# Small loads moved to SyncE behind x, tanh issued later, and the first heads' query steps done by halves

**Trace summary.** One profiled execution on the slowest core, in us unless ns is written; L12 is line 12 of the kernel. 1 busy time (PEld: TensorE's weight loads), 2 busy tenths in 40 slices (PEclk: granted clock), 3 DMA queues, 4 the chain that ended last, 5 costly groups with the idle time before them and its releaser, 6 DMA issues.

```text
span 196.7 us, 2878 instructions; the slowest of 8 cores (193.1 to 196.7 us)
## 1 busy us (share of the span) xinstructions
PE 155.0 (79%) x1040; PEld 110.0 (56%) x1040; DVE 154.6 (79%) x243; ACT 110.4 (56%) x142; POOL 115.6 (59%) x107
## 2 busy tenths in 40 slices
PE   0078599569896799998059978979989946999994
PEld 0033394246642444445038966959868725888993
DVE  0088979999999925999897796597998889989353
ACT  2016227673435474104984999786195798707760
POOL 1001795019995369995469779598667904167800
PEclk9999879858998579988657996999999975699999
DMA  5899997794850895079708996967999570001032
GB/s 125 157 315 302 313 346 257 178 272 147 302 172 0 186 391 172 0 250 355 255 0 290 312 308 237 338 264 245 313 302 341 237 280 7 3 0 30 27 99 66
DMA packets 8781, 40.29 MB, mean 205 GB/s; under 512 B 1346, under 2 KB 3522, under 8 KB 5056
## 3 DMA queue, kind: packets, MB, share of 16 engines
q1 hardware_dynamic: 8336, 40.05, 63.9%
q10 hardware_dynamic: 432, 0.07, 0.2%
HBM read 37.49 MB, written 1.05 MB: 196 GB/s over the span
## 4 chain that ended last, share of the span: by engine, by line
PE 37%; DVE 28%; DMA 12%; ACT 12%; issue 5%; POOL 3%; SPq 1%; DVEq 0%; POOLq 0%
PE work L1318 13%; DVE am L796 10%; PE work L1287 8%; DMA raw<-in_wgu 7%; ACT wT L620 6%; DMA xl<-in_x 5%; PE work L1231 4%; PE work L1215 3%; POOL stage L536 2%; PE work L1227 2%; PE work L1224 2%; DVE region L1043 2%; DVE region L1016 2%; DVE region L883 2%; DVE M L878 1%
## 5 line engine op out<-in xcount | busy, mean ns | idle before, releaser
L796 DVE TENSOR_REDUCE am<-raw 128x2 f32<-128x2050 f32 (+2 forms) x28 | 67.1, 2396 | 2.2 <-DMA raw<-in_wgu 1.1
L536 POOL TENSOR_SCALAR stage<-raw,rw 128x1024 int8<-128x1024 f32 x43 | 48.4, 1141 | 26.5 <-DVE rw L819 26.4
L620 ACT ACTIVATE wT<-slots 128x2048 bf16<-128x2048 int8 (+1 forms) x22 | 39.7, 1839 | 19.7 <-PE slots L1157 16.8
L1287 PE MATMUL work<-region,wT 128*128 128x256 bf16 (+1 forms) x352 | 43.3, 283 | 1.4 <-ACT region L757 1.0
L1287 PEld LDWEIGHTS work<-region,wT 128*128 128x128 bf16 (+1 forms) x352 | 35.5, 102 | 7.7 <-ACT region L757 1.8
L1318 PE MATMUL work<-region 128*128 128x128 bf16 x352 | 26.1, 233 | 1.7 <-ACT region L770 1.7
L1318 PEld LDWEIGHTS work<-region 128*128 128x128 bf16 x352 | 23.0, 105 | 5.0 <-ACT region L770 2.4
L1175 PE MATMUL work<-region,const 128*128 128x512 f32 x28 | 16.3, 732 | 11.8 <-DVE region L840 11.8
L663 ACT ACTIVATE region<-work 128x512 f32<-128x512 f32 x18 | 10.5, 596 | 20.6 <-PE work L1175 15.4
L540 POOL TENSOR_SCALAR stage<-raw,rw 128x2560 int8<-128x2560 f32 x6 | 14.4, 2398 | 9.8 <-DVE rw L822 8.8
L1157 PE MATMUL slots<-ident,stage 128*128 128x128 f32 x86 | 14.9, 299 | 6.2 <-POOL stage L536 6.0
(11 more groups left out here) (115 smaller groups left out, 232.9 us busy)
## 6 DMA issues: line engine op xcount, KB each, us to landing
raw<-in_wgu SPq DMA_DIRECT2D x21, 1024.0 KB, 8.6
raw<-in_wd SPq DMA_DIRECT2D x6, 1376.0 KB, 7.9
region<-in_wd SPq DMA_DIRECT2D x2, 1376.0 KB, 10.3
region<-in_ctx SPq DMA_DIRECT2D x2, 512.0 KB, 9.6
xl<-in_x SPq DMA_DIRECT2D x2, 512.0 KB, 10.5
region<-region SPq DMA_DIRECT2D x4, 256.0 KB, 4.0
out<-xl SPq DMA_DIRECT2D x7, 128.0 KB, 1.9
region<-in_w_rms SPq DMA_DIRECT2D x1, 512.0 KB, 6.9
```

The costliest lines, as they stand in the source:

```text
L536: pool.tensor_scalar(to[:, g * D:(g + 1) * D], raw_gu(u)[:, g, :], rw[:, u, g:g + 1], QMAX, ALU.mult, ALU.mult).then_inc(rounded_by_pool, 1)
L620: act.activation(wT[:, u % WT_SLOTS].rearrange("p g (b e) n -> p (g b) e n", e=QUAD)[:, 0:blocks], slot_bytes(at, 0, blocks), ACT.Copy).th ...
L796: dve.tensor_reduce(am[:, u, 0:n], src, AX_X, ALU.max, apply_absolute_value=True).then_inc(row_max_done, 1)
L1287: mm = pe.matmul(bank[0:n, g * L:(g + 1) * L], w, qT[:, k, :], start=(k == 0), stop=(k == NK - 1))
```

**Starting point.**

| what | us |
|---|---|
| time, median of 3 runs (lowest, highest) | 198.44 (197.78, 198.45) |
| the profiled execution, its time | 198.49 |
| its span, slowest core (all cores) | 196.7 (193.1 to 196.7) |
| busy: TensorE matmul, VectorE | 155.0, 154.6 |
| busy: GpSimd, ScalarE | 115.6, 110.4 |
| share of the chain that ended last: TensorE, VectorE, DMA, ScalarE | 37%, 28%, 12%, 12% |
| 8 first spectra of keys on TensorE: start, length | 11.12, 6.44 |
| 32 first correlation matmuls on TensorE: start, length | 23.25, 5.37 |
| tanh on ScalarE: start, length, idle before | 21.33, 0.20, 1.57 |

**Reference program.**

```python
def reference(x, ctx_4096, g_xattn, g_ffn, L0_ffn_rmsnorm_weight, L0_ffn_Wg, L0_ffn_Wu, L0_ffn_Wd):
    # attention by autocorrelation, H = 8 heads, L = 256 positions, D = 1024
    def _autocorrelation(Q, K, V):
        ...
        qf = jnp.fft.fft(q, axis=2)
        kf = jnp.fft.fft(k, axis=2)
        corr = jnp.fft.ifft(qf * jnp.conj(kf), axis=2).real
        topk = int(C * np.log(L))                       # 11
        w, idx = jax.lax.top_k(corr.transpose(0, 1, 3, 2), topk)
        w = jax.nn.softmax(w, axis=-1)
        for i in range(topk):                           # held values at the end: min(idx + pos, L - 1)
            g = jnp.minimum(idx[:, :, None, :, i] + pos, L - 1)
            out = out + w[:, :, None, :, i] * jnp.take_along_axis(v, g, axis=2)
    ...
    # feed-forward: rms norm, 8-bit rounding of tokens and of weight rows, silu(gate) * up, down
        q, s = _quant_act(x)
        Wgq, wsg = _quant_w(Wg)                         # rows' maxima / 127, then rounded
        ...
        h = jax.nn.silu(gate) * up
        q2, s2 = _quant_act(h)
        out = jnp.einsum('ti,di->td', q2, Wdq) * s2 * wsd.T
    ...
    x = x + jnp.tanh(g_xattn[0]) * _L0_xattn_ref(_layernorm(x, axis=-1), ctx_4096, ctx_4096)
    x = x + jnp.tanh(g_ffn[0]) * _L0_ffn_ref(_layernorm(x, axis=-1), L0_ffn_rmsnorm_weight, L0_ffn_Wg, L0_ffn_Wu, L0_ffn_Wd)
    return x
```

**Modification.** The identity's load goes from ScalarE's queue to SyncE's, behind x; the two gate values' loads go to SyncE's queue behind the last swap of held values. Tanh stands on ScalarE behind `weights(5)` instead of ahead of `weights(1)`. For the first heads, the query folds, spectra, products and correlations go odd half first, and the products are four operations of 512 columns instead of two of 1024. The mean and variance of each token tile follow its own statistics.

```diff
--- before.py
+++ after.py
@@ -488,6 +488,7 @@
             sp.dma_start(const[:, 0:C_FWDU], io["fwd"]).then_inc(fwd_in, 16)
             for t in range(NT):
                 sp.dma_start(xl[:, t, :], io["x"][:, t, :]).then_inc(x_in[t], 16)
+            sp.dma_start(ident[:, :], io["ident"]).then_inc(const_in, 16)
             sp.wait_ge(ctx_in[0], 16)
             load(0)
             sp.wait_ge(x_in[0], 16)
@@ -503,6 +504,8 @@
             for u in range(5, RMS_LOAD):
                 load(u)
             swap_held(1)
+            for n, name in enumerate(("g_x", "g_f")):
+                sp.dma_start(gates[:, n:n + 1], io[name].partition_broadcast(P)).then_inc(gate_in, 16)
 
             sp.wait_ge(mask_done, 2 * HEADS)
             sp.dma_start(w_rms, io["w_rms"].partition_broadcast(P)).then_inc(rms_in, 16)
@@ -551,7 +554,7 @@
                     if reader == "q":
                         pool.wait_ge(queries_done, 4)
 
-                    full(pool, reader, 0, 1)
+                    full(pool, reader, 0, 0 if reader == "q" else 1)
                     pool.tensor_tensor(dst[:, 0, :], src[:, 0, :], src[:, 1, :], ALU.add).then_inc(fold_done[1], 1)
                     pool.tensor_tensor(dst[:, 1, :], src[:, 0, :], src[:, 1, :], ALU.subtract).then_inc(fold_done[1], 1)
 
@@ -704,14 +707,8 @@
                     for i in range(2):
                         empty(WS[h][:, i, :], "wf", h, i)
 
-            act.dma_start(ident[:, :], io["ident"]).then_inc(const_in, 16)
-            for n, name in enumerate(("g_x", "g_f")):
-                act.dma_start(gates[:, n:n + 1], io[name].partition_broadcast(P)).then_inc(gate_in, 16)
             keys(0)
             normalise_second()
-            act.wait_ge(const_in, 32)
-            act.wait_ge(gate_in, 32)
-            act.activation(tanhs[:, :], gates[:, :], ACT.Tanh).then_inc(gate_done, 1)
             weights(1)
             odd(0)
             keys(1)
@@ -727,6 +724,8 @@
             weights(4)
             exponents(1)
             weights(5)
+            act.wait_ge(gate_in, 32)
+            act.activation(tanhs[:, :], gates[:, :], ACT.Tanh).then_inc(gate_done, 1)
             normalise_weights(1)
             weight_spectra(1, 0)
             weight_spectra(1, 1)
@@ -840,25 +839,33 @@
                 dve.tensor_tensor(dst[:, n, :], src[:, 0, :], src[:, 1, :],
                                   (ALU.add, ALU.subtract)[n]).then_inc(fold_done[0], 1)
 
-            def products(h):
-
-                if h == 1:
-
-                    full(dve, "corr", 0, 0)
+            def first_products():
+
+                for i in (1, 0):
+                    queries = full(dve, "q", 0, i)
+                    for n in range(2):
+                        wait_emptied(dve, ("k", "ks")[n], 0, i)
+                        dve.tensor_tensor(PT[:, n, i], queries, KS[0][:, n, i], ALU.mult).then_inc(products_done, 1)
+                dve.wait_ge(products_done, 4)
                 for i in range(2):
-                    full(dve, "q", h, i)
-                b = work_use("q", h, 0)[0]
+                    dve.sem_inc(freed("q", 0, i), 1)
+
+            def second_products():
+
+
+                full(dve, "corr", 0, 0)
+                for i in range(2):
+                    full(dve, "q", 1, i)
+                b = work_use("q", 1, 0)[0]
                 queries = work[:, b:b + 2, :]
-                for n in range(2):
-                    if (n, h) == (1, 1):
-                        dve.wait_ge(k_swapped, 32)
-                    else:
-                        for i in range(2):
-                            wait_emptied(dve, ("k", "ks")[n], h, i)
-                    dve.tensor_tensor(PT[:, n], queries, KS[h][:, n], ALU.mult).then_inc(products_done, 1)
-                dve.wait_ge(products_done, 2 * (h + 1))
                 for i in range(2):
-                    dve.sem_inc(freed("q", h, i), 1)
+                    wait_emptied(dve, "k", 1, i)
+                dve.tensor_tensor(PT[:, 0], queries, KS[1][:, 0], ALU.mult).then_inc(products_done, 1)
+                dve.wait_ge(k_swapped, 32)
+                dve.tensor_tensor(PT[:, 1], queries, KS[1][:, 1], ALU.mult).then_inc(products_done, 1)
+                dve.wait_ge(products_done, 6)
+                for i in range(2):
+                    dve.sem_inc(freed("q", 1, i), 1)
 
             def correlations(h):
                 even = heads(full(dve, "corr", h, 0))
@@ -933,8 +940,7 @@
                 dve.wait_ge(x_in[t], 16)
                 for c in range(2):
                     dve.bn_stats(bn[:, 0, t, c, :], xl[:, t, c * HALF:(c + 1) * HALF]).then_inc(stats_done, 1)
-            dve.wait_ge(stats_done, 4)
-            for t in range(NT):
+                dve.wait_ge(stats_done, 2 * (t + 1))
                 dve.bn_aggr(mv[:, t, :], bn[:, 0, t, :, :]).then_inc(mean_done, 1)
             dve.wait_ge(mean_done, 2)
             dve.tensor_scalar(veps, mv[:, :, 1], LN_EPS, None, ALU.add).then_inc(var_done, 1)
@@ -946,16 +952,16 @@
                 dve.tensor_scalar(qn[:, t, :], xl[:, t, 0:HALF], rstd[:, t:t + 1], nmr[:, t:t + 1], ALU.mult,
                                   ALU.add).then_inc(queries_done, 1)
             dve.wait_ge(queries_done, 2)
-            for n in range(2):
+            for n in (1, 0):
                 fold(qf, qn, n)
             dve.wait_ge(floors_set, 2)
             weights(1)
-            products(0)
+            first_products()
             weights(3)
             correlations(0)
             largest(0)
             keep(0)
-            products(1)
+            second_products()
             weights(7)
             weighted(0)
             correlations(1)
@@ -1170,8 +1176,8 @@
                         mm.then_inc(slot_full, 1)
                 done[0] = max(end, done[0])
 
-            def spectrum(name, first, src, h):
-                for i in range(2):
+            def spectrum(name, first, src, h, order=(0, 1)):
+                for i in order:
                     filled(pe.matmul(use(name, h, i), table(first, i), src[:, i, :], start=True, stop=True), name, h, i)
 
             def spectra(h):
@@ -1182,8 +1188,14 @@
                     spectrum("ks", C_FWDS, kf, h)
                 else:
                     held(0)
-                pe.wait_ge(fold_done[h], 4)
-                spectrum("q", C_FWD, qf, h)
+                if h == 0:
+                    pe.wait_ge(fold_done[h], 3)
+                    spectrum("q", C_FWD, qf, h, (1,))
+                    pe.wait_ge(fold_done[h], 4)
+                    spectrum("q", C_FWD, qf, h, (0,))
+                else:
+                    pe.wait_ge(fold_done[h], 4)
+                    spectrum("q", C_FWD, qf, h)
 
             def held(h):
 
@@ -1191,8 +1203,9 @@
                 spectrum("u", C_FWDU, last, h)
 
             def correlations(h):
-                pe.wait_ge(products_done, 2 * (h + 1))
                 for eo in (1, 0):
+
+                    pe.wait_ge(products_done, 6 if h else 2 if eo else 4)
                     bank = heads(use("corr", h, eo))
                     for n in range(HEADS):
                         for kind in range(2):
```

**Forecast.** VectorE and the loads were taken to bound the first 30 us together. The third block's landing gains 0.1 to 0.2 us, all else is absorbed: 198.44 less 0.2 gives 198.2 us, range 197.2 to 199.2 us.

**Outcome.** New time over old: 0.9905, so faster.

The changed kernel took 196.75 us (median of 8 runs, 195.68 to 197.52) against 198.56 us (median of 8 runs, 197.43 to 204.14) for the kernel before on the same chip. The ratio is 0.9905 with a 95% interval of 0.9877 to 0.9932, a gain of 1.9 us. The profiled execution took 196.82 us.

A forecast was written before the change was run, and what follows sets the result against it.

The forecast's parts named there:

- that landing gains only the gates' part, 0.1 to 0.2 us: Third weight block's landing: the identity, now behind x, stays ahead of it, so only moving the gate loads gains 0.1-0.2 us.
- The price of the small loads: Start of the kernel: all packets of ScalarE's queue took 0.2% of 16 engines' span, about 0.4 us of 196.7.
- the volume ahead of the third block: SyncE's queue: the identity still goes ahead of the third weight block, so its landing gains only 0.1 to 0.2 us.
- Either way the 0.94 us wait absorbs it: First products: up to 0.4 us more as halves vanishes in VectorE's 0.94 us wait for the third weight block.
- the correlations' early start is worth nothing: First heads: TensorE transposes the first weights before the correlations, and these wait for GpSimd until 22.97 us; no gain.
- The longer half products: First products on VectorE: four operations of 512 columns take up to 2.76 us instead of 2.36, 0.4 more.
- had long been ready before too: First correlations: the odd products were ready well before 22.97 us in the old kernel too, so earlier ones gain nothing.
- the chain still enters VectorE at the third weight block: First 30 us: the chain of waits enters VectorE from the third weight block, in flight from 13.17 us for 13.44 us.
- Tanh fits into idle time: ScalarE before 63.31 us, idle 2.41 us for the inverse sums: tanh's 0.2 us fits, provided the gates have landed.
- The feared late landing of the gates: Gates behind weight blocks hold ScalarE and the second weights past 63.31 us: about 199.6 us; slower overall had chance 0.12.
- up to 0.4 us sooner: Start: x, and with it norm, queries and products, may come up to 0.4 us sooner without ScalarE's queue loads.
- What is gained by 30 us reached the end unchanged: After the first correlations' sum at 29.05 us, VectorE carries the chain to about 65 us.

**Why the prediction was wrong.**

The prediction said 198.2 us, within 197.2 to 199.2. Measured were 196.75 us, ratio 0.9905 (0.9877 to 0.9932).

**The main cause** is that the first heads' products and the weight stream both start sooner, by two parts of the change whose gains about add up. The larger is the order of the first heads' work: TensorE's first query spectra start after one fold of VectorE's instead of two and the products take them by halves, which ends VectorE's wait for them. With that alone, all loads in their old place, the mean span of the cores at the lower clock fell by 1.1 us (ratio 0.9953, 0.9891 to 1.0015), and the search for the largest lags started 0.9 us sooner. The other part is that small loads no longer run on ScalarE's queue beside the first inputs. With the loads moved and everything whole that mean span fell by 0.6 us (ratio 0.9947, 0.9897 to 0.9996), and the search started only 0.2 us sooner, as VectorE now waited for the spectra on more cores. With both parts the ratio was 0.9905, and the search started 1.2 and 1.55 us sooner in two executions. In four executions with all three loads moved, one of them with whole products, one with everything whole, x was there at 9.96 to 10.20 us in the mean over the cores, in two with all three in their old place at 10.65 and 10.71. On the slowest core the row maxima of the third weight block started 1.63 us sooner (25.01 against 26.64), and the span was 1.7 us shorter. With the gate loads alone put back, now first on that queue, the ratio to the kernel before was 1.0033 (0.9978 to 1.0089), with the identity alone put back 0.9896 (0.9830 to 0.9961).

**The step that failed first: "that landing gains only the gates' part, 0.1 to 0.2 us".** The price of the small loads was taken from the busy share of their packets (0.2% of 16 engines' span, 0.4 us). Between the slowest cores the third block was there 1.63 us sooner; in the mean over the cores it was issued 0.8 us sooner (11.30 against 12.09) and x was there 0.75 us sooner. So the packets' busy time does not price what they do to the loads beside them. Their own time from issue to landing does not price it either: on core 1 before the two gate loads took 8.6 and 10.4 us for 0.5 KB each and the identity 9.1 us for 64 KB, but the identity took 9.1 us behind x as well, and put back alone it cost nothing that could be measured; the gate loads, issued at 50.8 and 51.5 us instead, still took 6.1 and 6.8 us. Only moving the loads showed it.

The Trainium skill, page "DMA: Bandwidth & Descriptors", section "Queues, rings and completion order", says that each DMA engine takes turns between the queue rows it has work for, a packet at a time. The direction agrees with the landings here: the context came at 6.38 us in the mean with the second queue in use and at 4.79 without. The Trainium skill, page "DMA: Bandwidth & Descriptors", section "Specifications", puts 512 bytes as the least size for line rate, and says that smaller pieces are read, modified and written. The gates' pieces have 4 bytes, but no run here separates the two reasons.

**Its second half: the volume ahead of the third block.** The prediction counted the bytes ahead of the third block, which the change leaves the same. But that block waits for its issue first: SyncE sends the second weight block and all behind it only when x's first tile is there. On the slowest core x was there 1.78 us sooner and the third block was sent 1.92 us sooner, at 11.25 instead of 13.17 us; its own time in flight grew by 0.30 us.

**"Either way the 0.94 us wait absorbs it", and "the correlations' early start is worth nothing".** This failed too, and with it the prediction put the larger part of the gain at nothing. The wait for the third block existed on core 1 before, the only one looked at, and on no other core of that execution. The longer half products were priced too high: they cost 0.12 us, not up to 0.4. On four of eight cores VectorE waited 1.3 to 1.5 us for the query spectra, after TensorE had stood idle for 4.3 to 5.1 us; on core 0 (4.94 us idle) its granted clock fell to 0.50, and four matmuls took 3.65 us instead of the 1.98 us at 1.00. With only the loads moved it was so on six of eight, core 1 among them. The halves removed the wait on all. That the odd products "had long been ready before too" was a misreading: on core 1 the two whole products ended at 22.97 us (20.61 and 2.36), just when the transposes started, and on four other cores the correlations waited 0.9 to 1.0 us for them.

**What held.** On the slowest core the chain still enters VectorE at the third weight block, with a wait of 0.79 us. Tanh fits into idle time (0.19 us at 59.16, the weights' wait for VectorE is 2.32 us). The feared late landing of the gates did not come: on core 0 they were there by 58.3 us (51.45 and 6.8), and tanh stood at 59.16. The gain from x, "up to 0.4 us sooner", had the right sign but not the size; it was 1.78 us between the slowest cores and 0.75 in the mean. What is gained by 30 us reached the end unchanged between the slowest cores (1.63 and 1.7 us), as the prediction assumed; in the mean over the cores of the same two executions 1.55 us at the search had become 0.9 us at the end.

**What stays open.** The split of the gain between the loads and the halves rests on ratios with intervals of about half a per cent to each side, on mean spans with errors of about 0.2 us, and on one profiled execution of each for the landings. What the gate loads cost in their old place, behind the identity, was not measured by itself. Whether the identity's place matters at all, and why a few hundred tiny packets delay the inputs by so much, was not shown.

**What to carry to other kernels.**

Don't price a small load on a second queue by its bytes or its packets' busy share, nor by its own time from issue to landing; move it in a kernel of its own and read when the loads beside it land, on all cores. Look at what the late input gates, above all further issues on the same queue. Read an eight-core program on several cores before saying that a wait "absorbs" a change: the slowest core can be the one on which a late input hides another wait. And before saying that two changes need each other, see whether their gains alone add up: 0.9947 and 0.9953 alone and 0.9905 together do.

**What the runs showed of the hardware that was not expected.**

- Two loads of 0.5 KB in 4-byte pieces took 5.1 to 8.6 and 8.1 to 10.4 us to land beside the inputs in the kernel before, and 6.1 and 6.8 us when issued at 50.8 and 51.5 us. With them first on ScalarE's queue no core had its context before 5.8 us, against 4.1 to 5.8 us in the changed kernel; behind the identity's load, in the kernel before, the earliest was at 4.5 us.
- The landing of the same context load differed by 5.2 us between the cores of one execution of the kernel before (4.5 to 9.7 us), by 1.7 us in the changed one (4.1 to 5.8), and by 2.6 us in a second execution of the changed one (4.0 to 6.6).
- The four query spectra took 1.98 us at a granted clock of 1.00 and 3.4 to 3.8 us where it had fallen to 0.50. Idle time of TensorE ahead of them does not tell which: 0.70 us left the clock at 1.00 and 4.94 us did not, but on one core of the kernel before they took 1.98 us after 3.31 us of idle time, and on one of the changed kernel 3.65 us after 2.51 us.
